# Values and gate inputs made in the middle of a step instead of at its end, in the steps whose bank carries no routing

## What was changed

`front_vp(n + 2)` moves from the end of a step to the place after `from_state` and before `queries(n + 1)`, except in steps that the new function `shared` names, where it stays. These are the steps of chunk 2 and later with b = 0 or 3. Of the 30 calls in the loop, 19 move: 8 in chunks 0 and 1, and those with b = 1 or 2 in chunks 2 to 6 and b = 1 in chunk 7. What `front_vp` waits for is unchanged.

```diff
+            def shared(c, b):
+
+                return routed(c) and b in (0, 3)
+
             def step(c, b):
                 n = c * 4 + b
                 nxt = (b + 1) % B
                 scores(n, b)
                 if n > 0:
                     g_back(n - 1)
                 from_state(n, b)
+                if n + 2 < NT and not shared(c, b):
+                    front_vp(n + 2, (b + 2) % B)
                 if n + 1 < NT:
                     queries(n + 1)
                 if n + 2 < NT:
...
                 values(n, b, 3)
-                if n + 2 < NT:
+                if n + 2 < NT and shared(c, b):
                     if routed(c) and b == 0:
                         until(pe, s["c_l"], c - BEHIND + 1)
                     if routed(c) and b == 3:
                         until(pe, s["c_cnt"], c - BEHIND + 1)
                     front_vp(n + 2, (b + 2) % B)
```

## What the kernel has to compute

```python
vp = _ln(x, in_ln_w, in_ln_b) @ W_in
v, p = jnp.split(vp, 2, axis=-1)              # values and gate inputs
q = softmax(_ln(x, ...) @ Wq + bq);  k = softmax(_ln(x, ...) @ Wk + bk)
k = (1.0 - smear) * k + smear * k_prev
attn = jnp.tril(jnp.einsum('bhid,bhjd->bhij', q / s, k / s) * mask)
o = jnp.einsum('bhij,bhjd->bhid', attn * norm[..., None], v)
x = x + ga * _ln(jax.nn.silu(p) * o @ W_out, ...)
logits = jnp.einsum('nd,ed->ne', h, Wg)       # h: the new x, normalised and modulated
top_logits, top_idx = jax.lax.top_k(logits, 2)
x = x + gb * sum(softmax(top_logits) * (gelu(h @ W1[e] + b1[e]) @ W2[e] + b2[e]))
```

## Baseline

| what | value |
|---|---|
| median of 3 executions | 574.05 us |
| profiled execution | 574.26 us, span 572.1 us |
| PE, DVE, ACT, POOL busy | 466.5, 424.1, 296.1, 342.1 us |
| `front_vp` (L1391), 64 matmuls | 37.6 us, 671 ns each |
| `front_vp`: idle of PE ahead of it | 2.4 us, for VectorE's L1064 |
| PE, DVE busy from 40 to 350 us | 8.91 and 8.50 of each 10 us |
| POOL busy from 40 to 350 us | 7.19 of each 10 us |
| granted TensorE clock, whole span | 0.927 |

### Profiler output for the unedited kernel

One profiled execution on the slowest core, in us unless ns is written; L12 is line 12 of the kernel. 1 busy time (PEld: TensorE's weight loads), 2 busy tenths in 40 slices (PEclk: granted clock), 3 DMA queues, 4 the chain that ended last, 5 costly groups with the idle time before them and its releaser, 6 DMA issues.

```text
span 572.1 us, 14729 instructions
## 1 busy us (share of the span) xinstructions
PE 466.5 (82%) x4187; PEld 354.8 (62%) x4187; DVE 424.1 (74%) x1407; ACT 296.1 (52%) x841; POOL 342.1 (60%) x461
## 2 busy tenths in 40 slices
PE   5375967999999889889799998658798859998790
PEld 3133544666666556556566665448798759998790
DVE  7839856998998798798796979764557635555477
ACT  1143544766766666576575656234564325555350
POOL 1223444767768878878878868746445555444351
PEclk9679887999999999999999999958899879999895
DMA  9200080000000100100101101112222222222736
GB/s 302 55 9 19 11 328 22 20 12 19 11 20 26 33 21 25 36 20 28 39 11 34 35 25 33 36 45 56 59 67 59 75 71 76 66 68 58 225 109 184
DMA packets 33646, 35.03 MB, mean 61 GB/s; under 512 B 6189, under 2 KB 29200, under 8 KB 33184
## 3 DMA queue, kind: packets, MB, share of 16 engines
q1 hardware_dynamic: 26080, 20.39, 12.6%
q0 software_dynamic: 4320, 8.47, 4.5%
q10 hardware_dynamic: 3168, 5.23, 3.1%
HBM read 18.72 MB, written 11.61 MB: 53 GB/s over the span
## 4 chain that ended last, share of the span: by engine, by line
PE 37%; DVE 22%; issue 15%; POOL 11%; DMA 8%; ACT 3%; another core or an unknown queue 2%; DVEq 1%; ACTq 1%; SPq 0%; POOLq 0%
PE SS L1576 7%; PE O L1587 4%; PE M L1587 3%; DVE Pm L925 3%; PE O L1434 3%; DMA expert_out<-kp,state 2%; PE PV L1391 2%; POOL expert_in L709 2%; PE SX L1412 2%; PE SX L1387 2%; DMA kp<-k 2%; DMA state<-expert_in 2%; ACT nt L517 2%; DVE nst L1022 2%
## 5 line engine op out<-in xcount | busy, mean ns | idle before, releaser
L605 ACT ACTIVATE Pm<-SS,smallt 128x128 f32<-128x128 f32 x284 | 80.7, 368 | 92.8 <-PE SS L1576 50.8
L771 POOL DMA_INDIRECT expert_out<-kp,state x71 | 70.7, 996 | 82.8 <-DVE kp L1254 59.5
L1576 PE MATMUL SS<-zT_all 128*128 128x128 f32 x568 | 79.7, 286 | 0.0
L1576 PEld LDWEIGHTS SS<-zT_all 128*128 128x128 f32 x568 | 74.0, 204 | 0.0
L1587 PE MATMUL O<-w2T,Pm 128*128 x288 | 42.1, 293 | 13.4 <-ACT Pm L605 12.9
L655 POOL TENSOR_TENSOR k<-ex,rk 128x256 f32<-128x256 f32 x32 | 20.8, 651 | 52.1 <-DMA kp<-k 46.2
L925 DVE TENSOR_TENSOR Pm<-SX,cst 128x1024 f32<-128x1024 f32 x32 | 39.1, 1222 | 16.8 <-PE SS L1412 10.2
L1434 PE MATMUL O<-Pm,vs 128*17 128x128 f32 x1024 | 48.5, 281 | 0.5 <-DVE Pm L925 0.5
L517 ACT ACTIVATE nt<-x_all,nshift,nrs 128x128 f32<-128x128 f32 x56 | 27.3, 487 | 38.2 <-POOL nshift L671 37.4
L1587 PEld LDWEIGHTS O<-w2T,Pm 128*128 128x128 f32 x288 | 37.9, 205 | 14.5 <-issue 14.3
L1587 PE MATMUL M<-w2T,Pm 128*128 x280 | 38.8, 283 | 5.2 <-ACT Pm L605 5.2
(11 more groups left out here) (257 smaller groups left out, 1287.6 us busy)
## 6 DMA issues: line engine op xcount, KB each, us to landing
state<-expert_in SPq DMA_DIRECT2D x71, 65.0 KB
kp<-k SPq DMA_DIRECT2D x32, 112.0 KB, 2.1
x_all<-in_x_dram SPq DMA_DIRECT2D x8, 256.0 KB, 6.7
w1T<-in_W1T_dram SPq DMA_DIRECT2D x1, 2048.0 KB, 9.2
w2T<-in_W2T_dram SPq DMA_DIRECT2D x1, 2048.0 KB, 14.8
y_all<-expert_out ACTq DMA_DIRECT2D x4, 512.0 KB, 5.0
out_dram<-x_all SPq DMA_DIRECT2D x6, 256.0 KB
expert_out<-kp,state POOLq DMA_INDIRECT x71
```

Of the source, the lines that this page charges most:

```text
L605: act.activation(hT[:, u % 2, k, :], S[u % 2][:, k * P:(k + 1) * P], ACT.Gelu, bias=smallt[:, bass.ds(e * 4 + k + SM_B1, 1)]).then_inc(s[" ...
L771: pool.indirect_dma_start(Y, bass.IndirectOffsetOnAxis(ap=xt[:, u, D + 1:D + 2].bitcast(I32), axis=0), ys[:, u, :], None, bounds_check=2 * ...
L1576: ins = pe.matmul(S[u % 2][:, k * P:(k + 1) * P], w1s[:, u % 4, k * P:(k + 1) * P], xT[:, u % 4, :], start=True, stop=True)
```

## Timing with the edit

Change in run time: +1.1%.

The changed kernel took 581.56 us (median of 10 executions, 579.00 to 585.54) against 575.46 us for the kernel before (10 executions, 572.66 to 579.38). The ratio is 1.0106 with a 95% interval of 1.0067 to 1.0145: about 6 us slower, clear of the noise and within 2%. All ratios here leave out the executions that are marked as slow, so a ratio need not be that of the two medians.

What follows compares the result with a forecast made beforehand. The prediction took several engines in turn as the bound: TensorE in chunks 0 and 1, VectorE in most later steps, GpSimd where it also sends rows. It summed 574 - 5 + 2.5 = 571.5 us, range 564 to 578.

Steps and rivals of the forecast that it cites:

- TensorE's work stays the same.: In the changed steps, `front_vp`, about 1.06 us from its start to the next scores, is moved on TensorE, not removed.
- Where TensorE waits ahead of `queries`, `front_vp` fills that wait.: Where TensorE waits for the first masked scores, as for 1.50 us, the next scores start up to 1.06 us earlier.
- The gain of 5 us in VectorE's waits for the scores.: VectorE's waits at the first masked scores sum to 16.8 us; some 10 us follow changed steps, half of these won.
- The cost of 2.5 us at VectorE's maximum.: Where TensorE is packed, `front_qk` comes 1.06 us later; VectorE pays about 1 us only without a lag, 2.5 us in all.
- No new wait for the bank.: ScalarE empties PV early in a step, before TensorE has passed `from_state`, so no new wait for the bank is expected.
- The slow rival, near 589 us.: VectorE falls back into step with the scores, pays 1.06 us in most of 19 moved calls; slower by over 2%: 0.08.

## Afterwards

### Why the prediction was wrong

I forecast 571.5 us with a range of 564 to 578, from 5 us won and 2.5 us lost. The kernel took 581.56 us, ratio 1.0106 (1.0067 to 1.0145).

**The main cause.** Most of the loss is time at half clock. The move takes 1.06 us of work from the end of a step, so that TensorE runs ahead and comes earlier to a wait that another engine ends. In step 19 (chunk 4, b = 3, where nothing moved) its wait for the masked scores ahead of the queries grew from 1.08 us to 1.94 us, and in step 22 one of 2.15 us, for which the profile names no releaser, stands ahead of the transposes of the outputs. In a profiled execution of 584.40 us the granted clock of TensorE falls behind these from 2.4 to 1.2 GHz (rows of 4 us around step 19 show 1.00, then 0.59 and 0.56, then 1.00), and the two steps take 1.6 and 1.3 us more. The long wait by itself cost step 19 nothing: in another profiled execution, of 574.28 us, it is 1.95 us with the clock at 1.00 behind it, and the step takes 9.96 us as in the kernel before. From the start of step 4 to that of step 31 the execution of 584.40 us took 8.7 us more than the kernel before, and the one of 574.28 us took 2.1 us more.

With one matmul whose result is thrown away put into such waits in chunks 2 to 7, the changed kernel came from a ratio of 1.0107 (1.0065 to 1.0149) to 1.0025 (0.9989 to 1.0060), while the same matmuls left the kernel before at 1.0008 (0.9977 to 1.0040). That is shown by these runs; which of the filled waits mattered most, they do not show. The mean granted clock of whole executions agrees: 0.917 over 10 executions of the changed kernel, against 0.926 over the 19 of the kernel before beside them, and 0.928 over 12 with the thrown-away matmuls, against 0.931 over the 23 of the kernel before beside those. Over a span of some 580 us, the fall from 0.926 to 0.917 is 2 x 0.009 x 580 = about 10 us more at half clock, estimated from these means, and 5 us of time lost if TensorE is busy all through it. The clock does not hold the whole loss: of 22 executions of the changed kernel, the 13 with a mean clock below 0.920 took 584.1 us on average and the other 9 took 579.4 us, which is still more than the 576.1 us of those 19.

The Trainium skill, TensorE: Matmul & The Clock Gate, section "Part 1: The HAM clock gate", describes two levels of the clock and a monitor of activity that runs free of the kernel. The traces agree as far as they go: the granted clock is 1.00 or 0.50 in them, and the same wait in step 19 is followed by a fall in one execution and not in another. That agrees with the 574.28 us of the execution without the fall, which shows no loss.

**"TensorE's work stays the same."** This is the step that failed. The work did, but I took its speed for constant and priced the order alone, so the sum had no term for the clock. In its place the runs showed 6.6 us between the two profiled executions of the same changed kernel (8.7 and 2.1 us over the kernel before): 2.2 us of it in step 4, where half clock lasted longer, and 3.9 us in steps 19, 22 and 30, where the clock fell behind a wait in one of them alone. The profile before had the material: a granted clock of 1.00 all through the routed steps, held with single waits of TensorE of up to 1.55 us, and falls among the steps only where TensorE had stopped for long, for 6.2 and 8.4 us, at 55 and 82 us.

**"Where TensorE waits ahead of `queries`, `front_vp` fills that wait."** It holds in the moved steps: in step 18 (chunk 4, b = 2) the wait of 1.50 us is gone from the trace of 574.28 us. But the next step, b = 3, keeps its call at the end, and there the wait grew from 1.08 to 1.95 us. I moved the wait in thought only as far as the scores, and not on to the next place where TensorE stops.

**The gain of 5 us in VectorE's waits for the scores.** These waits did shrink, from 16.8 to 10.9 us in the same trace. Steps 0 to 3 together became 1.3 us shorter; from step 4 on nothing was gained in sum, as VectorE waited for its maximum instead.

**The cost of 2.5 us at VectorE's maximum.** VectorE takes a maximum over the inputs of queries and keys, which TensorE now makes later. The mechanism was right and the size was off: the wait went from 1.1 us to 8.5 us, 7.4 us more against 5.9 us less at the scores. I took VectorE to keep its lag from one changed step to the next, and it met 13 of the 19 without enough of one. Even without a fall in the routed steps, the stretch from step 4 to step 31 took 2.1 us more than before and not less. Steps 9 and 26, where VectorE waits 0.95 and 0.99 us, hold 0.5 and 1.4 us of it.

**No new wait for the bank.** This held. The wait of 2.4 us of the calls that stayed, for the routing counts, is the same after.

**The slow rival, near 589 us.** I had named as the way to slower that VectorE falls back into step with the scores and pays 1.06 us in most moved calls. It did wait for its maximum in 13 of the 19 changed steps, 0.3 to 1.0 us each, but the execution with these waits and without falls in the routed steps took 574.28 us. With the call put behind the inputs of queries and keys, so that in the step looked at the maximum waits no longer, the loss stayed (1.0102, 1.0024 to 1.0180), though VectorE then waits elsewhere. The rival's direction came true, in the main for a reason that it didn't name.

**Which calls.** With only the 8 early calls moved the ratio is 1.0020 (0.9978 to 1.0062), with only the 11 late ones 1.0135 (1.0062 to 1.0208): the loss is shown only for the late calls, in steps where TensorE has slack to wait in, and for the early ones the interval allows anything from none to 0.6%.

What stays open: step 4 has a longer half clock, and takes 11.0 to 11.4 us instead of 8.8, in four of the five traces in which the early calls are moved (the changed kernel in its execution of 584.40 us, with the thrown-away matmuls, with the early calls alone, and with the call put behind the inputs of queries and keys), and in none of the three in which they are not. What prolongs it was not tested, and the time of the early calls alone shows no clear loss. The 0.25% that is left with the thrown-away matmuls is within its interval of nothing.

### What to carry to other kernels

When work is moved out of an engine's queue, follow the engine to its next wait, also in steps that the change doesn't touch, and add up how long it then stands still in one piece. On TensorE a longer single wait can cost more than its own time when the granted clock falls behind it, as in step 19 here: nothing without the fall, 1.6 us with it. Where the time of the profiled execution is not that of the timed ones, take a second trace before explaining anything from the first.

### What the runs showed of the hardware

A wait of TensorE of 1.94 us, between stretches in which it was busy, was followed by about 7 us of half clock between 248 and 256 us in one execution; a wait of 1.95 us at the same place was followed by none in another. At half clock a pair of 128-column transposes took 0.64 instead of 0.38 us and four matmuls with the state took 1.06 instead of 0.61 us. Matmuls whose result is thrown away, put into such waits, cost nothing that can be measured in the kernel before (1.0008, 0.9977 to 1.0040) and brought the changed kernel 0.8% closer to it (1.0107 to 1.0025).
